# Gated attention and FFN: bytes of x transposed in pairs, shifts on GpSimd, and another order in the front

### What does this kernel compute?

```python
def fake_quant(x, scale, zp):
    q = jnp.clip(jnp.round(x / scale + zp), 0, 255)
    return (q - zp) * scale
...
x = x + tanh(g_xattn[0]) * matmul(fake_quant(layernorm(x)), fake_quant(ctx))
x = x + tanh(g_ffn[0]) * (layernorm(x) @ (weight * weight_scale).T + bias)
```

### What does the change do?

Two bytes of `x_u8` are taken as one bf16 element, so that a tile is transposed in four pieces in place of eight; the copy out of PSUM takes the bytes apart and subtracts the zero point, and the pass that wrote `x_q` is gone. Context rows are loaded in an order that fits the pairs. GpSimd computes the shifts `x_delta` in place of VectorE. Loads, casts of the weight and the lists of all engines are put in another order: x of tile 3 is loaded behind the first context, x of tiles 4 to 7 and the bias ahead of the second context. The weight tiles 0 to 3 are cast by ScalarE, 4 to 7 by GpSimd (before: 2 and 5 by ScalarE, the others by GpSimd). The transposes of x tiles 4 to 7 all stand between the passes of the fourth FFN product, and VectorE copies tiles 6 and 7 out of PSUM, ScalarE 4 and 5.

```diff
-        x_u8 = sb("x_u8", [P, 2, D], u8)
-        x_q = sb("x_q", [P, SLOTS, D], bf16)
+        x_u8 = sb("x_u8", [P, NT, D], u8)
...
-    ctx_rows = ctx_kv.rearrange("b (k p) n -> b k p n", p=P)
+    ctx_rows = ctx_kv.rearrange("b (j p r) n -> b j r p n", p=P, r=PAIR)
...
# SyncE
             load_ctx(0, 2)
-            load_ctx(0, 3)
+            for k in range(KH - 1, KT):
+                load_ctx(0, k)
             load_x(3)
-            for k in range(KH, KT):
-                load_ctx(0, k)
             for k in range(KT):
                 sp.dma_start(w_raw[:, k, :], w_rows[k]).then_inc(w_in[k], 16)
-            for k in range(KH):
+            for t in range(TPB, NT):
+                load_x(t)
+            sp.dma_start(bias_g[:, :], bias.partition_broadcast(P)).then_inc(bias_in, 16)
+            for k in range(KT):
                 load_ctx(1, k)
-            load_x(TPB)
-            for k in range(KH, KT):
-                load_ctx(1, k)
-            sp.dma_start(bias_g[:, :], bias.partition_broadcast(P)).then_inc(bias_in, 16)
-            for t in range(TPB + 1, NT):
-                load_x(t)
...
# GpSimd, in x_root(t), and the list
+                pool.wait_ge(x_alpha_ready, t + 1)
+                pool.wait_ge(x_nmean_ready, t + 1)
+                nc.gpsimd.tensor_scalar(x_delta[:, t:t + 1], x_nmean[:, t:t + 1], x_alpha[:, t:t + 1], zero1, ALU.mult,
+                                        ALU.add).then_inc(x_delta_ready, 1)
...
             centre_ctx(1, 3)
-            x_root(4)
+            add_bias(0)
+            x_root(7)
             centre_ctx(1, 4)
             centre_ctx(1, 5)
-            x_root(5)
+            add_bias(1)
             centre_ctx(1, 6)
             centre_ctx(1, 7)
...
+            add_bias(2)
+            add_bias(3)
...
# ScalarE, the list
+            for k in ACT_W:
+                cast_w(k)
             normalise(0)
-            cast_w(5)
             keep_high(0)
...
# VectorE
             def keep_xT(t):
-                dve.wait_ge(xT_ready, t + 1)
-                nc.vector.tensor_copy(aT[:, t % SLOTS, :, :].rearrange("p k m -> p (k m)"),
-                                      xT_banks(t)[:, t % 2, :]).then_inc(aT_dve, 1)
+                dve.wait_ge(xT_ready, bank_T_count(t))
+                nc.vector.tensor_scalar(aT_pairs(t), bytes_T(t), zero1, None, ALU.subtract).then_inc(aT_dve, 1)
...
+            keep_xT(2)
+            quantise_ctx(5)
+            centre_ctx(7)
             x_statistics(3)
...
             add_attention(0)
             y_statistics(0)
+            keep_xT(3)
             add_attention(1)
...
             add_ffn(2)
-            x_shift(7)
-            centre_x(6)
-            centre_x(7)
+            keep_xT(6)
+            keep_xT(7)
             add_ffn(3)
...
# TensorE
-                for k in range(KT):
-                    cols = slice(k * P, (k + 1) * P)
-                    last = nc.tensor.transpose(bank[:, t % 2, cols], x_q[:, t % SLOTS, cols], ident_bf[:, :])
+                pairs = x_u8[:, t, :].bitcast(bf16)
+                for j in range(PAIRS):
+                    cols = slice(j * P, (j + 1) * P)
+                    last = nc.tensor.transpose(pairs_T(t)[:, cols], pairs[:, cols], ident_bf[:, :])
...
+            first_attention((1,), range(5, KT))
+            first_attention((2,), range(5, KT))
             transpose_x(3)
...
-            pe.wait_ge(aT_ready, 1)
+            pe.wait_ge(aT_dve, 4)
             pe.wait_ge(y_ready, 1)
-            attention(3)
+            first_attention((3,), range(5))
             pe.wait_ge(y_ready, 2)
             transpose_y(0)
+            first_attention((3,), range(5, KT))
...
-            pe.wait_ge(y_ready, 4)
-            transpose_x(4)
-            transpose_x(5)
             pe.wait_ge(out_ready, 2)
 
             def transpose_last_x():
-                for t in range(TPB + 2, NT):
-                    pe.wait_ge(aT_ready, t - 4)
+                for t in range(TPB, NT):
                     transpose_x(t)
 
             ffn(3, transpose_last_x)
```

More of the change, by code:

```diff
@@ L26, in gated_quant_matmul_ffn_kernel @@
     EPS = 1e-5
-    POOL_W = (0, 1, 3, 4, 6, 7)
-    ACT_W = (2, 5)
-    CTX_BY_DVE = (KT - 1,)
+    PAIR = 2
+    PAIRS = KT // PAIR
+    ACT_W = (0, 1, 2, 3)
+    POOL_W = (4, 5, 6, 7)
+    ACT_CTX0 = (0, 1, 2, 3, 4, 6, 7)
+    POOL_CTX0 = (0, 1, 2, 3, 4, 5, 6)
+    AT_ACT = (4, 5)
+    AT_DVE = (0, 1, 2, 3, 6, 7)
     LATE_BIAS = TPB - 1
@@ L36, in gated_quant_matmul_ffn_kernel @@
     out_rows = out.rearrange("b (t p) d -> (b t) p d", p=P)
-    ctx_rows = ctx_kv.rearrange("b (k p) n -> b k p n", p=P)
+    ctx_rows = ctx_kv.rearrange("b (j p r) n -> b j r p n", p=P, r=PAIR)
+    ctx_in_order = ctx_kv.rearrange("b (k p) n -> b p k n", p=P)
     w_rows = w_t.rearrange("(k p) n -> k p n", p=P)
@@ L43, in u8_count, with ctx_q_count @@
     def u8_count(b, k):
-        return (KT - len(CTX_BY_DVE)) * b + k + 1
+        return ACT_CTX0.index(k) + 1 if b == 0 else len(ACT_CTX0) + k + 1
+    def ctx_q_count(b, k):
+        return POOL_CTX0.index(k) + 1 if b == 0 else len(POOL_CTX0) + k + 1
     def norm_count(t):
@@ L84, in gated_quant_matmul_ffn_kernel @@
         inv2 = sb("inv2", [P, 1], fp32)
+        nzero1 = sb("nzero1", [P, 1], fp32)
         nzero2 = sb("nzero2", [P, 1], fp32)
@@ L112, in gated_quant_matmul_ffn_kernel, with T_place, pairs_T, bytes_T @@
         spare_bank = pb("spare_bank", [P, D], fp32)
-        def xT_banks(t):
-            return (spare_bank if t < TPB else att_bank)[:, :].bitcast(bf16).rearrange("p (s d) -> p s d", s=2)
+        def T_place(t):
+            return (t % 2, t // 2) if t < TPB else (t // 2 % 2, t % 2)
+        def pairs_T(t):
+            bank = spare_bank if t < TPB else att_bank
+            s, h = T_place(t)
+            return bank[:, :].bitcast(bf16).rearrange("p (s h c) -> p s h c", s=2, h=2)[:, s, h, :]
+        def bytes_T(t):
+            bank = spare_bank if t < TPB else att_bank
+            s, h = T_place(t)
+            return bank[:, :].bitcast(u8).rearrange("p (s h j m r) -> p s h j r m", s=2, h=2, j=PAIRS, r=PAIR)[:, s, h]
+        def bank_T_count(t):
+            return t + 1 if t < TPB else t + 2 - t % 2
+        def aT_pairs(t):
+            return aT[:, t % SLOTS, :, :].rearrange("p (j r) m -> p j r m", r=PAIR)
         def yT_banks(t):
@@ L142, in gated_quant_matmul_ffn_kernel @@
         x_alpha_ready, x_nmean_ready, x_delta_ready = sem("x_alpha_ready"), sem("x_nmean_ready"), sem("x_delta_ready")
-        x_u8_dve, x_u8_act, x_q_ready, xT_ready = sem("x_u8_dve"), sem("x_u8_act"), sem("x_q_ready"), sem("xT_ready")
-        aT_ready, aT_dve = sem("aT_ready"), sem("aT_dve")
+        x_u8_dve, x_u8_act, xT_ready = sem("x_u8_dve"), sem("x_u8_act"), sem("xT_ready")
+        aT_act, aT_dve = sem("aT_act"), sem("aT_dve")
         ctx_u8_dve = sem("ctx_u8_dve")
@@ L182, in load_ctx @@
                 if b == 1:
-                    if k in CTX_BY_DVE:
+                    if k in ACT_CTX0:
+                        sp.wait_ge(ctx_u8_ready, u8_count(0, k))
+                    else:
                         sp.wait_ge(ctx_u8_dve, 1)
-                    else:
-                        sp.wait_ge(ctx_u8_ready, u8_count(0, k))
-                sp.dma_start(ctx_raw[:, k, :], ctx_rows[b, k]).then_inc(ctx_in[k], 16)
+                sp.dma_start(ctx_raw[:, k, :], ctx_rows[b, k // PAIR, k % PAIR]).then_inc(ctx_in[k], 16)
             for h in range(NH):
@@ L231, in _ @@
                         sp.wait_ge(gen_att_done, TPB * b)
-                    sp.dma_start(ctx_raw[:, :, :], ctx_rows[b].rearrange("k p n -> p k n")).then_inc(gen_ctx_in, 16)
+                    sp.dma_start(ctx_raw[:, :, :], ctx_in_order[b]).then_inc(gen_ctx_in, 16)
                 with sp.Fori(0, NT) as t:
@@ L272, in centre_ctx @@
             def centre_ctx(b, k):
-                pool.wait_ge(ctx_u8_ready, u8_count(b, k))
+                if b == 1 or k in ACT_CTX0:
+                    pool.wait_ge(ctx_u8_ready, u8_count(b, k))
+                else:
+                    pool.wait_ge(ctx_u8_dve, 1)
                 nc.gpsimd.tensor_scalar(ctx_q[:, k, :], ctx_u8[:, k, :], nzero2[:, :], 1.0, ALU.add,
@@ L289, in _, with scale_bias @@
             units()
+            def scale_bias():
+                pool.wait_ge(bias_in, 16)
+                nc.gpsimd.tensor_scalar(bias_g[:, :], bias_g[:, :], tanh_g[:, 1:2], 1.0, ALU.mult,
+                                        ALU.mult).then_inc(bias_ready, 1)
+                pool.wait_ge(bias_ready, 1)
             x_root(0)
-            pool.wait_ge(quant_ready, 2)
+            pool.wait_ge(quant_ready, 3)
+            centre_ctx(0, 0)
             x_root(1)
-            centre_ctx(0, 0)
             centre_ctx(0, 1)
@@ L297, in _ @@
             centre_ctx(0, 3)
-            x_root(3)
             centre_ctx(0, 4)
@@ L301, in _ @@
             centre_ctx(0, 6)
-            pool.wait_ge(x_q_ready, TPB)
-            cast_w(0)
```

(182 more changed lines are left out.)

### What did one profiled run look like?

The page is one execution under the profiler, slowest core; times in us unless marked ns, Lnnn a source line. Parts: engine busy times, 40 slices in busy tenths (PEclk is TensorE's granted clock), DMA queues, the critical chain, the costliest instruction groups (busy, mean ns, idle before and its releaser), DMA issues.

```text
span 119.2 us, 1776 instructions
## 1 busy us (share of the span) xinstructions
PE 105.4 (88%) x657; PEld 58.7 (49%) x662; DVE 88.0 (74%) x143; ACT 51.5 (43%) x49; POOL 60.9 (51%) x66
## 2 busy tenths in 40 slices
PE   3987649999899999999942999999999999999990
PEld 3976425454446455464512444446455464464570
DVE  0669795948685996998998003888987999999321
ACT  4034969460993999934295300043527012030000
POOL 3313589772973659846999600022209999500000
PEclk9999999999999999999999589999999999999999
DMA  3999999999999993000044403000000040040431
GB/s 98 285 352 422 422 408 414 404 407 410 412 408 405 411 405 157 0 0 3 0 176 180 180 0 155 21 0 0 0 0 5 0 176 0 0 175 1 176 121 63
DMA packets 6489, 21.62 MB, mean 181 GB/s; under 512 B 848, under 2 KB 1104, under 8 KB 6480
## 3 DMA queue, kind: packets, MB, share of 16 engines
q1 hardware_dynamic: 6336, 21.50, 46.2%
q10 hardware_dynamic: 144, 0.00, 0.1%
HBM read 17.31 MB, written 4.19 MB: 180 GB/s over the span
## 4 chain that ended last, share of the span: by engine, by line
PE 54%; DVE 17%; POOL 8%; issue 7%; DMA 6%; ACT 5%; SPq 1%; DVEq 0%; POOLq 0%
PE spare_bank L732 15%; PE ffn_bank L732 10%; DMA y<-x 6%; PE att_bank L715 5%; PE yT_bank L715 5%; DVE x_q L476 5%; POOL ctx_q L274 5%; PE ffn_bank L777 4%; PE ffn_bank L715 4%; PE spare_bank L715 3%; DVE x_stats L441 3%; PE yT_bank L706 2%; DVE y L487 2%; POOL x_alpha L261 2%; DVE y L520 2%
## 5 line engine op out<-in xcount | busy, mean ns | idle before, releaser
L287 POOL TENSOR_TENSOR y<-y,bias_g 128x1024 f32<-128x1024 f32 x8 | 22.9, 2886 | 0.1
L357 ACT ACTIVATE ctx_u<-ctx_raw,par,inv 128x1024 uint8<-128x1024 f32 x15 | 18.0, 1231 | 4.9 <-DMA ctx_raw<-ctx_kv 4.9
L380 ACT ACTIVATE norm<-y,y_beta,y_alpha 128x1024 f32<-128x1024 f32 (+1 forms) x9 | 10.2, 1142 | 19.0 <-POOL y_beta L269 16.8
L266 POOL TENSOR_TENSOR y_alpha<-y_var,neg_half 128x1 f32<-128x1 f32 x8 | 4.4, 550 | 26.8 <-DVE y_var L491 26.8
L274 POOL TENSOR_SCALAR ctx_q<-ctx_u,nzero 128x1024 bf16<-128x1024 uint8 x15 | 16.9, 1137 | 1.5 <-ACT ctx_u L357 1.5
L732 PE MATMUL spare_bank<-w,n_hi 128*128 128x512 f16 x64 | 14.6, 379 | 0.8 <-ACT n_hi L387 0.8
L715 PE MATMUL att_bank<-ctx_q,aT 128*128 128x512 bf16 x46 | 11.8, 380 | 3.7 <-POOL ctx_q L274 3.7
L732 PE MATMUL spare_bank<-w,n_lo 128*128 128x512 f16 x64 | 14.6, 379 | 0.0
L544 DVE SCALAR_TENSOR_TENSOR w_differs<-w,w_raw 128x1024 uint8<-128x1024 f16 x8 | 14.2, 1789 | 0.0
L441 DVE BATCH_NORM_STATS2 x_stats<-y 128x6 f32<-128x512 f32 x16 | 10.4, 681 | 4.4 <-DMA y<-x 4.4
L732 PE MATMUL ffn_bank<-w,n_lo 128*128 128x512 f16 x48 | 12.5, 422 | 0.0
(11 more groups left out here) (78 smaller groups left out, 159.2 us busy)
## 6 DMA issues: line engine op xcount, KB each, us to landing
ctx_raw<-ctx_kv SPq DMA_DIRECT2D x16, 512.0 KB, 14.1
w_raw<-w_t SPq DMA_DIRECT2D x8, 512.0 KB, 15.7
y<-x SPq DMA_DIRECT2D x7, 512.0 KB, 16.2
out<-y SPq DMA_DIRECT2D x7, 512.0 KB, 2.6
y<-x SPq DMA_DIRECT2D x2, 256.0 KB, 3.1
bias_g<-bias SPq DMA_DIRECT2D x1, 512.0 KB, 16.0
out<-y SPq DMA_DIRECT2D x1, 256.0 KB, 2.0
out<-y SPq DMA_DIRECT2D x2, 128.0 KB, 2.0
```

The costliest lines, as they stand in the source:

```text
L287: nc.gpsimd.tensor_tensor(y[:, t, :], y[:, t, :], bias_g[:, :], ALU.add).then_inc(y_bias_ready, 1)
L357: nc.scalar.activation(ctx_u8[:, k, :], ctx_raw[:, k, :], ACT.Identity, bias=zero2, scale=inv2[:, :]).then_inc(ctx_u8_ready, 1)
L380: nc.scalar.activation(norm[:, t % 2, cols], y[:, t, cols], ACT.Identity, bias=y_beta[:, t:t + 1], scale=y_alpha[:, t:t + 1]).then_inc(nor ...
```

### How fast was the old version?

| | before |
|---|---|
| median of three | 120.68 us |
| the profiled execution's own time | 120.99 us |
| its span in the trace | 119.2 us |
| TensorE (PE) busy | 105.4 us, 88% |
| VectorE (DVE) busy | 88.0 us, 74% |
| ScalarE (ACT) busy | 51.5 us, 43% |
| GpSimd (POOL) busy | 60.9 us, 51% |
| granted clock of TensorE, mean | 0.986 |
| same, from 66 to 82 us | 0.89 |

### What did the forecast say?

TensorE was taken to bound the kernel, busy almost without a gap from about 17 us. 120.7 - 6.5 (fourth FFN product) - 0.5 (front) + 1.5 (bias additions, clock) = 115.2 us, range 112.8 to 118.0.

### Did it help?

New time over old: 0.958, so faster.

The kernel after takes 115.59 us (median of four, 115.36 to 116.03) against 120.72 us of the kernel before in the same comparison: a ratio of 0.958, 95% interval 0.954 to 0.963. Its profiled execution took 116.03 us, with a span of 114.2 us. Every ratio leaves out executions over 1.5% slower than the kernel's fastest, so that it need not be the quotient of the medians beside it: with the shifts moved alone these are two of four (124.64 us, the profiled one, and 124.70, at a granted clock of 0.972 against 0.986), and of that profile only the stretch around the fourth FFN product is read.

A forecast was written before the change was run, and what follows sets the result against it.

The forecast's parts named there:

- slow clock: Low pass of the fourth FFN product, 5.30 us against 3.62 for the high pass: 1.7 us at lower clock would go.
- The gap, forecast at 6.5 us: Fourth FFN product: shorter wait between passes, earlier transposes gone and slow clock gone, 6.5 us together, all on the path.
- 3.6 us less of gap: TensorE's wait between high and low pass of the fourth FFN product would shrink from 4.8 us to about 1.2.
- earlier transposes: Transposes outside the place between the fourth FFN product's passes would go, saving 1.2 us; all four tiles' transposes stand there.
- the vanished centring passes: VectorE's two centrings, 5.10 us from 60.15, which the fourth product's low pass waits for, would vanish with direct byte transposes.
- The earlier loads of x: x of the second batch is loaded ahead of its context; named beside the vanished centrings, without a size of its own.
- The front, forecast 0.5 us shorter: Start to the first FFN matmul, at 33.02 us before: that matmul would come half a microsecond earlier.
- the first attention tile: In the front: it should finish some 3 us earlier than 25.73, where its sum starts; little reaches the end.
- The two hindrances: Front: ScalarE's four weight casts ahead of a normalisation; tile 3, four loads later, waiting on VectorE behind tile 0's statistics.
- The bias additions, forecast to cost 1 us: Between context centrings on GpSimd, they hold back the fourth tile's result, costing the second batch about 1 us.
- The clock behind the idle stretch before tile 3: Front: a 3 us idle stretch before tile 3 may lower the clock, costing 0.5 us on average.
- losses of 1.5 forecast: The sum's +1.5 us: about 1 us for GpSimd's bias additions, 0.5 us for a lower clock before tile 3.

### Why was the prediction right, and where its terms were off?

The forecast was 115.2 us, in a range of 112.8 to 118.0; measured were 115.59.

**The main cause.** The time came out of one place: the stretch between the high and the low pass of the fourth FFN product, where TensorE waited for x tiles 6 and 7 of the second batch, and the slow clock behind it. In the profiled executions the way from the first FFN matmul to that low pass became 5.13 us shorter, and the pass itself 1.68 us (5.30 to 3.62): 6.8 us. What held those tiles up was VectorE's list. When the kernel after got VectorE's old list for the second batch back (centring passes, own shifts, statistics of tiles 6 and 7 behind them), with the new loads and the other engines' lists kept but for those four shifts, the gap returned at 7.1 us and the kernel took 123.15 us.

**The gap, forecast at 6.5 us: right in size.** The sum was 3.6 us less of gap, 1.2 us of earlier transposes and 1.7 us of slow clock. Measured were 4.06 us of gap (4.79 to 0.73), 1.07 us ahead of the high pass, where the earlier transposes stood, and 1.68 us of slow clock: 6.8 us.

**Its reason was named too narrowly.** The prediction gave the vanished centring passes the main part and named the shifts and the loads beside them. The passes alone, taken out of the kernel before, left 1.8 us of the 4.8 us gap and gave 117.16 us. But put back alone into the kernel after they brought no gap at all; that kernel took 117.07 us, and lost its 1.5 us later, by bias additions that GpSimd finished later. The shifts moved to GpSimd alone kept the whole gap (4.8 us), and the kernel took 122.8 us. So the gap needed two things at once: statistics and shifts queued so late on VectorE that tile 7 became ready only around the end of the high pass or later, and centring passes behind that, of 2.6 to 2.9 us each beside GpSimd's bias additions (0.74 us at best without). The new order takes away the first, the transposed bytes the second; either is enough for most of the gain in this stretch, and both together leave room: tile 7's bytes are there 2 us ahead of need. The earlier loads of x, which the prediction also named, were not run alone: with them and VectorE's old list the gap was 7.1 us, and without them, with the passes gone, 1.8 us.

**The front, forecast 0.5 us shorter: wrong in sign in the profiled execution.** The step that failed is the first attention tile. It was to finish some 3 us earlier, of which half a microsecond would be left at the first FFN matmul; its sum started 0.58 us earlier (25.15 us in place of 25.73), and the first FFN matmul came 1.10 us later (34.12 in place of 33.02). Two things in that execution have nothing to do with the lists. The unchanged 80 warm-up transposes took 7.40 us in place of 5.90: they followed each other at 107 ns until 7.9 us, and at 56 ns behind that, where the kernel before went over to the fast pace at 4.7 us. That held tile 0's bytes, ready at 7.65, back to 9.24. And the second context tile was quantised at 10.61 in place of 10.28, so the loads came 0.33 us later. In the run with the passes put back, whose front is the same, the warm-up took 0.68 us less than in after, and the first FFN matmul came 0.67 us sooner, at 33.45. That is 22.34 us behind the quantisation of the second context tile; it was 22.74 in before and 23.51 in after. So, as an estimate from these three profiles, the front by itself is at most some 0.4 us shorter, and the rest goes with warm-up and loads of one execution. The run with 48 warm-up transposes (115.62 us) did not confirm it, since its loads came later still.

The two hindrances that the prediction saw in the front were there. The four casts on ScalarE, until 30.85, held up a normalisation whose input was ready at 29.40. Tile 3's copy on VectorE stood behind tile 0's statistics, and TensorE waited 1.73 us for it. Taking that wait away gained nothing: with tile 3 loaded four tiles earlier the kernel took 115.42 us, and TensorE waited 1.30 us for ScalarE's normalised rows in its place.

**The bias additions, forecast to cost 1 us: no such loss.** They do hold VectorE for 4.42 us ahead of the fourth tile's sum, which starts at 68.90. But the slack behind it was just enough: normalised rows of the fifth tile are there at 75.62, and TensorE takes them at 75.77. From the start of the low pass to that point it is 13.97 us, and 13.82 in before with the 1.68 us of slow clock taken off. The stretch from the low pass to the end is 0.71 us longer all the same: 0.15 us of it stand at this point, some 0.3 us lie behind VectorE's last addition, where only output leaves, and the rest was not traced to one wait. That the slack is used up is seen in the run with the passes back: there the fourth tile's sum starts 1.6 us later, counted from the low pass, and TensorE waited 1.55 us.

**The clock behind the idle stretch before tile 3, forecast to cost 0.5 us on average: nothing.** The stretch was 1.73 us and not 3, and the granted clock of after was 0.997 to 1.0 in all four executions; its view gives 1.00 for the warm-up too, and so does not show the slow pace there. The idle stretches of this front (the longest 2.4 us) are broken by filling matmuls. With the bytes in pairs alone and the old, fewer fillers, an idle stretch of 3.5 us was followed by 0.66 and 0.77 of full clock for 6 us. What kept the clock up was not isolated: with the fillers of after and the shorter warm-up, a stretch of 2.75 us was followed by 0.63.

The sum by stages: 119.2 + 1.1 - 5.13 - 1.68 + 0.71 = 114.2 us of span. The change of 5.0 us is 0.5 short of the forecast 5.5: the front is off by 1.6 us, and against it stand 0.8 us (losses of 1.5 forecast, 0.7 measured) and 0.3 us of the gap.

### What carries over to other kernels?

Before a pass is blamed for a wait, look at when its input became ready and at what stood ahead of it in the same queue: here the passes made no gap once the statistics in front of them had been moved up (they cost 1.5 us elsewhere), and one of 7 us with the statistics late. A gap that two causes make together goes away with either, so test by putting back both, not by one alone. And where a change uses up the slack of a neighbouring chain, as the bias additions did here, the next small addition is paid in full: a sum 1.6 us later made TensorE wait 1.55 us.

### What did the runs show of the hardware?

- The centring of VectorE (1024 bytes in each partition from SBUF to bf16 in SBUF) took 0.74 us at best and 2.91 us beside a bias addition of GpSimd that started within 0.01 us of it and took 2.35; the pair beside three additions took 5.52 us. VectorE's copies out of PSUM, with the same subtraction, took 1.24 us each while GpSimd was at work all the time. The Trainium skill, "SBUF — State Buffer", section "Who interferes with whom", says that a VectorE instruction in a mode that uses two ports shares a port pair with GpSimd, and that whichever is later blocks for the whole instruction. The times agree with it in both orders. Where the addition came first by 0.19 us (shifts moved alone) or at about the same time (VectorE's old list), the centring ended 0.54 to 0.55 us behind the addition, which kept its 2.35 us. Where the centring came first by 0.17 us (kernel before, at 56.16 us), it kept its 0.74 us and the addition took 2.79. No run here took the bias addition away alone.
- The same 80 warm-up transposes took 5.89 to 7.40 us in the seven profiles that have them; all began at 107 ns a transpose and went over to 56 ns, between 4.7 and 7.9 us. And the second context tile was quantised between 10.21 and 11.84 us in all profiles. One profile of a front is thus good to about a microsecond.
